# Scan stage of a macaron block: another slot table, row norms on ScalarE, a term through PSUM

**Profile.** The page is one execution under the profiler, slowest core; times in us unless marked ns, Lnnn a source line. Parts: engine busy times, 40 slices in busy tenths (PEclk is TensorE's granted clock), DMA queues, the critical chain, the costliest instruction groups (busy, mean ns, idle before and its releaser), DMA issues. The chain is left out here.

```text
span 2517.0 us, 37665 instructions
## 1 busy us (share of the span) xinstructions
PE 2151.6 (85%) x11316; PEld 1603.6 (64%) x11317; DVE 1452.3 (58%) x2126; ACT 1146.9 (46%) x1808; POOL 1453.9 (58%) x1222
## 2 busy tenths in 40 slices
PE   7999999996675787878879687887786999999998
PEld 5558999996243545445454544545454657999997
DVE  4422222222398998998999999999924422222222
ACT  2113444443456564655656566565411113444443
POOL 1174444443179787797878879788701074444443
PEclk9999999998777797988979898888887999999999
DMA  4414222223011111111111111111005413232232
GB/s 167 155 52 141 48 47 49 46 48 72 22 43 36 44 29 44 39 47 39 31 51 30 47 39 44 29 30 51 26 17 167 159 51 96 46 48 48 47 49 35
DMA packets 95580, 145.25 MB, mean 58 GB/s; under 512 B 14656, under 2 KB 70656, under 8 KB 93024
## 3 DMA queue, kind: packets, MB, share of 16 engines
q1 hardware_dynamic: 64032, 106.28, 13.0%
q0 software_dynamic: 31424, 37.53, 9.2%
HBM read 103.12 MB, written 40.65 MB: 57 GB/s over the span
## 5 line engine op out<-in xcount | busy, mean ns | idle before, releaser
L1060 POOL TENSOR_TENSOR b_dB<-b_dtz,b_Bn 128x512 f32<-128x512 f32 x512 | 647.6, 1276 | 215.7 <-DVE b_h L1486 156.8
L1486 DVE TENSOR_TENSOR_SCAN b_h<-b_dA,b_state,b_dB 128x512 f32<-128x512 f32 x512 | 643.1, 1268 | 42.3 <-ACT b_dA L1188 33.5
L1242 PE MATMUL b_pH<-const,b_h 128*128 128x128 f32 x2048 | 357.7, 308 | 268.4 <-DVE b_acc L1504 208.4
L1242 PEld LDWEIGHTS b_pH<-const,b_h 128*128 128x128 f32 x2048 | 267.6, 157 | 441.3 <-issue 189.0
L1188 ACT ACTIVATE b_dA<-b_dt,b_negA 128x512 f32<-128x512 f32 x512 | 350.9, 689 | 398.4 <-DVE b_h L1486 391.3
L1504 DVE SCALAR_TENSOR_TENSOR b_acc<-b_pH,b_C,b_acc 128x512 f32<-128x512 f32 x360 | 263.4, 732 | 50.9 <-PE b_pH L1242 50.9
L339 POOL DMA_INDIRECT out<-c_ys,c_slot_ids x71 | 112.3, 1582 | 151.1 <-DVE c_ys L728 136.5
L339 POOL DMA_INDIRECT x<-a_ys,a_slot_ids x71 | 112.5, 1584 | 150.8 <-DVE a_ys L728 136.5
L390 ACT ACTIVATE a_x_all<-Wa 128x1024 f32 x142 | 149.9, 1057 | 77.2 <-PE a_pU L514 35.4
L390 ACT ACTIVATE c_x_all<-Wc 128x1024 f32 x142 | 150.0, 1057 | 76.8 <-PE c_pU L514 34.4
L1070 POOL TENSOR_TENSOR b_acc<-b_acc,b_part 128x512 f32<-128x512 f32 x120 | 154.8, 1290 | 15.0 <-ACT b_part L1205 15.0
(11 more groups left out here) (285 smaller groups left out, 4009.2 us busy)
## 6 DMA issues: line engine op xcount, KB each, us to landing
b_Bn<-b_rows SPq DMA_DIRECT2D x128, 256.0 KB, 3.3
Wa<-moe SPq DMA_DIRECT2D x8, 1536.0 KB, 7.1
Wc<-moe SPq DMA_DIRECT2D x8, 1536.0 KB, 6.9
a_x_all<-x SPq DMA_DIRECT2D x16, 256.0 KB, 7.9
normed_a<-a_xnb SPq DMA_DIRECT2D x16, 256.0 KB, 2.1
x<-a_ys SPq DMA_DIRECT2D x16, 256.0 KB, 2.3
b_xf<-x SPq DMA_DIRECT2D x8, 512.0 KB, 3.9
b_xb<-x SPq DMA_DIRECT2D x8, 512.0 KB, 3.9
```

The costliest lines, as they stand in the source:

```text
L1060: g.tensor_tensor(dB[:, u % B_BUFS, :], dtz[:, q, k, :], Bn[:, n % 2, :], ALU.mult).then_inc(s_dB, 1)
L1242: last = t_.transpose(bank[:, i * P:(i + 1) * P], part, ident)
L1486: v_.tensor_tensor_scan(h[:, n % H_BUFS, k, :], dA[u % A_BANKS][:, :], dB[:, u % B_BUFS, :], initial=state[:, n, k:k + 1], op0=ALU.mult, o ...
```

**Timings so far.**

| what | value |
|---|---|
| time, median of 3 (lowest to highest) | 2511.73 us (2510.03 to 2513.06) |
| profiled execution's own time; its span | 2518.81 us; 2517.0 us |
| busy share of the span: PE, DVE, ACT, POOL | 85%, 58%, 46%, 58% |
| busy in 1250 to 1400 us, inside stage b: PE, DVE, ACT, POOL | 123.04, 133.86, 86.59, 119.15 us of 150 |
| last batch-norm statistics ahead of the first scan (start); first scan (start) | 623.03 us; 682.79 us |
| granted TensorE clock, mean | 0.919 |

**Task.**

```python
x = x + 0.5 * ffn(layernorm(x))                # stage a, experts
x = x + attn(layernorm(x))                     # stage b, scan
x = x + 0.5 * ffn(layernorm(x))                # stage c, experts

def attn(x):
    residual = x
    h = rmsnorm(x, norm1_w)                    # x * rsqrt(mean(x*x) + 1e-6) * w
    z = (h @ in_proj.T) * sigmoid(h @ gate_proj.T)     # 4096 x 512
    dt = softplus(z @ dt_w.T + dt_b)
    B, C = split(z @ x_proj.T)                 # 16 states each
    s[l] = exp(dt * A) * s[l-1] + dt * z * B   # for each of 512 channels x 16 states
    x = residual + (sum_n(s * C) + z * Dp) @ out_proj.T
    hn = rmsnorm(x, ffn_norm_w)
    return x + (silu(hn @ gate.T) * (hn @ up.T)) @ down.T
```

**Change tried.** The front part's row norm is no longer taken of a written layer norm. Its two normalisations (residual and hrow) become one scale and one shift for each row: GpSimd takes one power of eight columns, the vector engine makes two shifts, and ScalarE writes `hrow` and `yln` straight from `xf`. The squares, the mean and the power of the front part are gone. In the softplus the value 1 + e is written by ScalarE into the PSUM bank that held the product, and the vector engine reads it there. The slot table is new, and some waits of TensorE name another semaphore.

```diff
 AT = {
-    "statistics": 0, "variance": 1, "pow": 2, "layernorm": 3, "front_squares": 4, "front_mean": 7, "front_rms": 7,
-    "front_row": 9, "front_turn": 14, "hT": 14, "gate": (16, 20, 24, 29), "in": (18, 22, 26, 31),
-    "gate_tanh": (18, 22, 26, 31),
-    "z": (21, 25, 29, 32), "residual": 20, "C": 37, "C_copy": 39, "B": 33, "B_copy": 35,
-    "dt": (35, 37, 40, 42, 45, 48, 50, 53), "dt_exp": (39, 44, 50, 55), "dt_low": (41, 46, 52, 56), "dt_less": (42, 47, 53, 57),
-    "dt_log": (48, 57), "dt_sum": (49, 50, 58, 59), "dtz": (50, 51, 59, 60),
-    "sum_turn": (5, 6, 7, 8), "ssm": (10, 11, 12, 13), "out": (14, 15, 16, 17), "xa": (18, 20),
-    "back_squares": (21, 21), "base": (18, 20), "back_mean": 21, "back_rms": 21, "back_row": 24, "back_turn": 25,
-    "hnT": 27, "ffn_gate_product": (29, 34, 39, 44, 49, 54), "ffn_up_product": (29, 36, 41, 46, 51, 56),
-    "ffn_tanh": (31, 36, 41, 46, 51, 56), "ffn_gate": (32, 37, 42, 47, 52, 57),
-    "ffn_product": (33, 38, 43, 48, 53, 58), "down": (60, 61, 62, 63, 64, 65, 66, 67), "x2": (65, 69),
+    "statistics": 0, "variance": 1, "pow": 2, "shift": 3, "hrow": (4, 5, 6, 7), "front_turn": 11, "hT": 12,
+    "gate": (15, 19, 22, 24), "in": (18, 20, 23, 26), "gate_tanh": (17, 20, 23, 25), "z": (19, 22, 25, 28),
+    "residual": (29, 30, 32, 33), "B": 30, "B_copy": 32, "C": 34, "C_copy": 36,
+    "dt": (31, 33, 38, 40, 41, 43, 46, 48), "dt_exp": (35, 42, 48, 50), "dt_low": (37, 43, 49, 52), "dt_less": (38, 44, 50, 53),
+    "dt_log": (45, 53), "dt_sum": (46, 47, 55, 56), "dtz": (48, 49, 57, 58),
+    "sum_turn": (5, 6, 7, 8), "ssm": (9, 10, 11, 12), "out": (13, 14, 16, 17), "xa": (16, 19), "back_squares": (17, 20),
+    "base": (17, 20), "back_mean": 21, "back_rms": 21, "back_row": (23, 24, 24, 25), "back_turn": 26, "hnT": 27,
+    "ffn_gate_product": (28, 35, 39, 44, 49, 53), "ffn_up_product": (32, 37, 42, 47, 51, 55),
+    "ffn_tanh": (30, 36, 40, 46, 50, 54), "ffn_gate": (31, 37, 41, 47, 51, 55), "ffn_product": (34, 39, 44, 49, 53, 57),
+    "down": (59, 60, 61, 62, 63, 64, 65, 66), "x2": (64, 68),
 }
...
# SyncE: the load of the next xf
-                    if n == 6 and xf_load:
+                    if n == 10 and xf_load:
...
# GpSimd, front part
                 if u == AT["pow"]:
-                    pool.wait_ge(s_ve, c + 1)
-                    g.tensor_tensor(rstd[:, :], ve[:, :], nhalf[:, :], ALU.pow).then_inc(s_rstd, 1)
-                if u == AT["front_rms"]:
-                    rms(0, c)
+                    pool.wait_ge(s_ve, 2 * (c + 1))
+                    g.tensor_tensor(scale[:, :, :], ve[:, :, :], nhalf[:, :, :], ALU.pow).then_inc(s_scale, 1)
...
# ScalarE, front part
-                if u == AT["front_squares"]:
-                    act.wait_ge(s_ln, CT * (c + 1))
-                    squares(0, hrow, squares_before(0, c), range(CT))
-                if u == AT["front_row"]:
-                    act.wait_ge(s_rr[0], c + 1)
-                    for t in range(CT):
-                        a.activation(hrow[:, t, :], hrow[:, t, :], ACT.Copy, scale=rr[:, 0, t:t + 1]).then_inc(s_hrow, 1)
+                for t in range(CT):
+                    if u == AT["hrow"][t]:
+                        act.wait_ge(s_shift, 2 * (c + 1))
+                        a.activation(hrow[:, t, :], xf[:, t, :], ACT.Identity, bias=shift[:, 1, t:t + 1],
+                                     scale=scale[:, 1, t:t + 1]).then_inc(s_hrow, 1)
+                    if u == AT["residual"][t]:
+                        if not isinstance(c, int) or c > 1:
+                            act.wait_ge(s_xa, 2 * (c - 1))
+                        a.activation(yln[:, q, t, :], xf[:, t, :], ACT.Identity, bias=shift[:, 0, t:t + 1],
+                                     scale=scale[:, 0, t:t + 1]).then_inc(s_y, 1)
...
-                        a.activation(eo[:, b % 2, :], ea[:, b % 2, :], ACT.Copy, bias=1.0).then_inc(s_eo, 1)
+                        act.wait_ge(s_relu, n + 1)
+                        a.activation(pF[bank][:, :], ea[:, b % 2, :], ACT.Copy, bias=1.0).then_inc(s_eo, 1)
...
# ScalarE, back part: the four row scalings of `back_row` and the two pairs of `back_squares` by the new table
...
# TensorE: front_turn, dt (blocks 2 and 3), sum_turn
-                    wait(pe, s_ea0, EB * c)
-                    wait(pe, s_relu, EB * c)
+                    wait(pe, s_gain, EB * c)
                     if not isinstance(c, int) or c > 1:
-                        pe.wait_ge(s_ssm, EB * (c - 1))
+                        pe.wait_ge(s_ssm, EB * (c - 1) - 2)
...
-                                    pe.wait_ge(s_ea0, c * EB + b - 1)
-                                    pe.wait_ge(s_relu, c * EB + b - 1)
+                                    pe.wait_ge(s_gain, c * EB + b - 1)
...
-                            pe.wait_ge(s_ea0, fronts * EB)
-                            pe.wait_ge(s_relu, fronts * EB)
+                            pe.wait_ge(s_gain, fronts * EB)
...
# vector engine, front part
-                    v_.tensor_scalar(ve[:, :], mv[:, :, 1], LN_EPS, None, ALU.add).then_inc(s_ve, 1)
-                if u == AT["layernorm"]:
-                    dve.wait_ge(s_rstd, c + 1)
-                    wait(dve, s_hT, DC * c)
-                    normalise(hrow, s_ln)
-                if u == AT["front_mean"]:
-                    mean_square(0, c)
-                if u == AT["residual"]:
-                    if not isinstance(c, int) or c > 1:
-                        dve.wait_ge(s_xa, 2 * (c - 1))
-                    normalise(yln[:, q], s_y)
+                    v_.tensor_scalar(ve[:, 0, :], mv[:, :, 1], LN_EPS, None, ALU.add).then_inc(s_ve, 1)
+                    v_.tensor_scalar(ve[:, 1, :], mv[:, :, 1], 1.0 + RMS_EPS, LN_EPS * RMS_EPS, ALU.mult, ALU.add).then_inc(s_ve, 1)
+                if u == AT["shift"]:
+                    dve.wait_ge(s_scale, c + 1)
+                    for i in (1, 0):
+                        v_.scalar_tensor_tensor(shift[:, i, :], mv[:, :, 0], -1.0, scale[:, i, :],
+                                                op0=ALU.mult, op1=ALU.mult).then_inc(s_shift, 1)
...
                         dve.wait_ge(s_eo, c * EB + b + 1)
-                        v_.scalar_tensor_tensor(eo[:, b % 2, :], eo[:, b % 2, :], 1.0, ea[:, b % 2, :],
+                        wait(dve, s_less, c * EB + b - 1)
+                        v_.scalar_tensor_tensor(eo[:, b % 2, :], pF[DT_BANK[b]][:, :], 1.0, ea[:, b % 2, :],
                                                 op0=ALU.subtract, op1=ALU.subtract).then_inc(s_gain, 1)
```

More of the change, by code:

```diff
@@ L839, in mamba @@
         mv = sb("mv", [P, CT, 2])
-        ve = sb("ve", [P, CT])
-        rstd = sb("rstd", [P, CT])
+        ve = sb("ve", [P, 2, CT])
+        scale = sb("scale", [P, 2, CT])
+        shift = sb("shift", [P, 2, CT])
         sq = sb("sq", [P, D])
[L843 to L846, removed]
+        ssq = sb("ssq", [P, CT])
+        ms = sb("ms", [P, CT])
+        rr = sb("rr", [P, CT])
+        nhalf = sb("nhalf", [P, 2, CT])
         half1 = sb("half1", [P, DC])
@@ L883, in mamba @@
         s_ve = sem("ve")
-        s_rstd = sem("rstd")
-        s_ln = sem("ln")
+        s_scale = sem("scale")
+        s_shift = sem("shift")
         s_y = sem("y")
         s_sq = sem("sq")
-        s_ms = [sem(f"ms{i}") for i in range(2)]
-        s_rr = [sem(f"rr{i}") for i in range(2)]
+        s_ms = sem("ms")
+        s_rr = sem("rr")
         s_hrow = sem("hrow")
@@ L943, in of @@
             return u0 // EB, u0 % EB, q if 0 <= u < UNITS else 1 - q, c * UNITS + u
[L945 to L951, removed]
         def softplus(eng, g, u, c, q):
@@ L1025, in _ @@
             g = nc.gpsimd
-            g.memset(nhalf[:, :], -0.5).then_inc(s_init, 1)
+            g.memset(nhalf[:, :, :], -0.5).then_inc(s_init, 1)
             g.memset(state[:, :, :], 0.0).then_inc(s_init, 1)
             pool.wait_ge(s_init, 2)
-            def rms(side, c):
-                pool.wait_ge(s_ms[side], c + 1)
-                g.tensor_tensor(rr[:, side, :], ms[:, side, :], nhalf[:, :], ALU.pow).then_inc(s_rr[side], 1)
             def front(u, c, q):
                 if u == AT["pow"]:
-                    pool.wait_ge(s_ve, c + 1)
-                    g.tensor_tensor(rstd[:, :], ve[:, :], nhalf[:, :], ALU.pow).then_inc(s_rstd, 1)
-                if u == AT["front_rms"]:
-                    rms(0, c)
+                    pool.wait_ge(s_ve, 2 * (c + 1))
+                    g.tensor_tensor(scale[:, :, :], ve[:, :, :], nhalf[:, :, :], ALU.pow).then_inc(s_scale, 1)
             def back(u, c, q):
@@ L1048, in back @@
                 if u == AT["back_rms"]:
-                    rms(1, c)
+                    pool.wait_ge(s_ms, c + 1)
+                    g.tensor_tensor(rr[:, :], ms[:, :], nhalf[:, 0, :], ALU.pow).then_inc(s_rr, 1)
             def input_of_scan(u, c, q):
@@ L1162, in back @@
                         act.wait_ge(s_xa, 2 * c + i + 1)
[L1163 to L1168, removed]
```

(16 more changed lines are left out.)

**After the run.** Run time went down by 3.1%.

| | before | after |
|---|---|---|
| time, median (lowest to highest) | 2512.39 us (2510.03 to 2514.27) | 2433.77 us (2432.16 to 2435.47) |
| profiled execution's own time; its span | 2518.81 us; 2517.0 us | 2432.16 us; 2430.4 us |
| first scan (start) to last scan (end) | 682.79 to 1822.97 us | 679.71 to 1738.99 us |
| granted TensorE clock, mean of the span | 0.919 | 0.939 |

The ratio is 0.9688 (95% interval 0.9671 to 0.9704): 78.6 us less, where 53 were forecast.

A forecast was written before the change was run, and what follows sets the result against it. The vector engine was taken to bound the scan stage; 6.0 us of work plus 1 us of waits per chunk, 7 x 7.0 = 49 us, plus 4 us for the first front part: 2511.7 - 53 = 2458 us, range 2432 to 2484.

The forecast's parts named there:

- The vector engine bounds the scan stage: Scan stage: vector engine busy 135.6 of 148 us, so what leaves its queue leaves the time nearly one to one.
- The size of that work: Vector engine's queue, per chunk: work that leaves less work that comes, net 6.0 us.
- The normalisations: Vector engine, per chunk: four into hrow (2.9 us) and four into yln (2.8 us) go to ScalarE.
- the tiny operations that came: Vector engine, per chunk: one more tiny addition and two tiny multiplications, 0.5 us each, cost 1.5 us.
- the mean of squares that went: Vector engine, per chunk: one mean of squares leaves, 0.5 us.
- The term: Softplus correction on the vector engine: read from PSUM it takes 0.73 us instead of 1.06, 1.3 us for four.
- ScalarE has room for the norms: Scan stage: ScalarE, with 61 us idle in 148, takes over the normalisations into hrow and yln.
- The waits: Vector engine's scan-stage waits, 11 us per chunk together: 1 us goes from ScalarE's share, nothing from TensorE's.
- The first front part: Front part alone before the scans: loses a chain of squares, mean and power, an estimated 4 us.
- The way to the slower side: TensorE's front turn waits for the vector engine, clock stays 0.50, accumulation's 6.4 us wait triples: 2552 us; slower 0.08.

**Why the prediction held in its direction and missed most of the waits.**

The change brought 78.6 us (2512.39 to 2433.77, ratio 0.9688); I had forecast 53, and the time lies at the low edge of the range of 2432 to 2484. The main cause has two parts of like size, which add. The new slot table alone, with the old work, made the kernel 41.5 us faster (2471.82 us), and the moved work alone, in the old table, 34.7 us (2478.59). The product of the two ratios, 0.9693, lies inside the interval of the whole, 0.9671 to 0.9704. That the total came inside the range is partly luck: the range was wide enough to hold a term that was off by 27 us.

**The vector engine bounds the scan stage, so work taken from its queue leaves the time nearly one to one.** Held in the main. With the new work in the old table the engine was busy 46.8 us less, and the kernel 34.7 us faster, although that placement made a new wait of 18.1 us for ScalarE's squares. With only the softplus term put back into SBUF, the changed kernel took 9.5 us more, for 10.3 us more of busy time. In the new table all the moved work together gave 38.1 us (2471.82 to 2433.77) for 46.9 us of busy time, or 43.1 without the excess of one term of 4.49 us: between four fifths and nine tenths, as the wait for TensorE's transposes grew from 5.5 to 15.4 us with the shorter queue.

**The size of that work: 6.0 us per chunk, 42 for seven chunks.** About right. It was 46.9 us between the two traces, and 39.6 without the excess of two instructions. The normalisations were 40.6 us (5.8 per chunk, forecast 5.7), the tiny operations that came cost 1.5 us per chunk as forecast, and the mean of squares that went 0.7 (forecast 0.5). The term was 14.0 us between the two traces (28 instructions, 1.18 to 0.68 us) against 9.2. But two of the 28 took 4.34 and 4.53 us in the profiled execution of the kernel before, and 0.69 and 0.87 us at the same places of a kernel that differed from it only in doubled transposes; with those the term is 6.7 us. The stretch from which I took 1.06 us for one held one of the two. Without them the sum of the parts is 39.6 of work, 34.0 of idle time and 5.7 outside the scans, 79.3 us beside the 78.6 of the medians.

**Why the term is cheaper from PSUM.** Both its inputs lay in SBUF while GpSimd worked. The same instruction took 0.69 us in the lone first front part, where GpSimd does nothing, and beside it 1.18 us on average, or 0.93 without the two long ones. In the changed kernel, with one input in PSUM, it took 0.68 us beside GpSimd, and 1.08 us with nothing changed but that input put back into SBUF. The Trainium skill, page "SBUF — State Buffer", section "Who interferes with whom", says that a VectorE instruction with two SBUF inputs contends with a GpSimd instruction that reads SBUF, and that one with at most one SBUF input doesn't, outside the 2-port performance modes; for the term the trace agrees. The normalisations, which read one tile from SBUF, got dearer beside GpSimd too (0.41 to 0.82 us); no row shows the mode in which they ran.

**ScalarE has room for the norms.** Held: it took over eight instructions of 0.59 us per chunk, gave up four squares and four row scalings, and was busy 658.4 us in the scan stage before and after.

**The waits: 1 us per chunk from ScalarE, nothing from TensorE.** This is the step that failed, and the term of the sum that was mis-sized: 7 us forecast, 34.0 us measured between the traces (idle time 87.0 to 53.0 us). The wait for TensorE's transposes, for which I had put zero, fell from 45.6 to 15.4 us; that for ScalarE's decay fell by 13.1 us. I had tied the transposes' wait to the granted clock, which falls to 0.50 in the thin slots, and reasoned that the new table leaves these slots thin. The clock did stay low: with the new table and the old work it was 0.58 in slots 4 to 8 of chunk 2 and 0.51 in slots 12 to 16, against 0.50 and 0.54 before. And yet the wait for transposes fell from 45.6 to 5.5 us in that kernel. So the clock was the wrong handle for most of the wait. With TensorE's transposes doubled in the thin slots instead, the clock of the slots behind them rose from 0.50 to 0.61 and from 0.85 to 1.00, and the time stayed the same (2511.55 against 2513.29 us): the wait for transposes fell by 8.8 us and that for ScalarE's decay rose by 9.2. The Trainium skill, page "TensorE: Matmul & The Clock Gate", section "Why this matters for your kernels", advises to keep TensorE without idle gaps between bursts, lest its clock drop; the trace agrees on the drop (TensorE was busy 1.77 of 4.98 us ahead of the stretch at 0.50), and here the time didn't follow.

What made the wait is the order in TensorE's queue. Its timeline in the kernel before, from slot 14 of chunk 2 on (start, duration, engine, line, what, count):

```profile
989.65 1.12 PE L1242 MATMUL b_pH<-const,b_h 128*128 128x128 f32 x4 [1.38 <-DVE b_acc L1504]
990.56 1.92 PE L1242 MATMUL b_pF<-const,b_hrow 128*128 128x128 f32 x8
992.27 3.52 PE L1317 MATMUL b_pK<-w_out_w,b_z 128*128 128x256 f32 x8
...
998.23 1.88 PE L1263 MATMUL b_pF<-b_hT,w_gate_w 128*128 128x512 f32 x4
999.95 1.89 PE L1317 MATMUL b_pK<-w_out_w,b_z 128*128 128x256 f32 x8
1001.67 0.60 PE L1242 MATMUL b_pH<-const,b_h 128*128 128x128 f32 x4
1002.11 1.89 PE L1317 MATMUL b_pK<-w_out_w,b_z 128*128 128x256 f32 x8
1003.84 0.60 PE L1242 MATMUL b_pH<-const,b_h 128*128 128x128 f32 x4
```

and the vector engine's at the end of the same stretch:

```profile
1000.95 1.27 DVE L1486 TENSOR_TENSOR_SCAN b_h<-b_dA,b_state,b_dB 128x512 f32<-128x512 f32 x1
1004.56 0.75 DVE L1504 SCALAR_TENSOR_TENSOR b_acc<-b_pH,b_C,b_acc 128x512 f32<-128x512 f32 x1 [2.34 <-PE b_pH L1242]
```

From 989.65 us on TensorE has no gap. It makes the front turn, four groups of out products and the first gate product, and the four transposes that the vector engine needs next (0.60 us) stand behind each of them in the queue. Those that start at 1003.84 us, at full clock, end a wait of 2.34 us of the vector engine. With the transposes of slots 7 to 15 doubled the same wait was 2.33 us. The new table takes the front turn out of this run, into slot 11, and puts the out products of slots 14 and 15 with a gate product into 13 to 15. The positions of slots 9 to 28 alone gave 24.2 us and cut the wait for transposes from 45.6 to 20.6 us; the front turn with its copies and the sums ahead of it alone gave 9.2 us. A part of the 24.2 is no wait: the residual's normalisations took 5.7 us less with other neighbours. The remaining 17 us of the table lie in its later rows by difference only. How much of the whole the lower clock still costs stays open.

**The first front part: 4 us.** 3.1 us: the chain of squares, mean and power went, but the one power of eight columns takes 1.67 us there where the first of the two powers took 1.04, and two shifts follow it.

**The way to the slower side: TensorE waits for the vector engine at its front turn and its clock stays low.** The wait exists and is small, 3.7 us over five chunks, in slots where TensorE had room (busy 4.4 of 8.7 us in slots 8 to 11 of chunk 2); the mean clock rose, from 0.86 to 0.90 in the scan stage.

**What to carry to other kernels.**

In a pipeline of in-order queues, read two things for each stretch: what the bounding engine does, and what stands in the other engines' queues ahead of the small product it waits for. A wait for a short instruction is by itself no sign of a slow engine or a low clock; where the releasing engine has no gap ahead of it, list its queue, and count the neighbours that could stand elsewhere. A new order and less work are separate gains that can be tested apart with two kernels, and here they added. And before a mean from one profile goes into a sum, look at its longest single instructions: here two of 28 made 7.3 us of it.

**What the runs showed of the hardware.**

- Instructions of the vector engine get dearer by their neighbours. In the kernel before a normalisation of 256 columns took 0.41 us alone and from 0.40 to 1.36 us beside GpSimd (0.82 on average for hrow). The term with both inputs in SBUF took 0.69 us alone and, beside GpSimd, 0.90 us on average in three kernels whose table is the old one from slot 30 on, 0.93 us in the kernel before without its two long ones, and 1.08 us in the new table.
- Twice in the trace of the kernel before, a term with both inputs in SBUF lasted 4.34 and 4.53 us while GpSimd ran three instructions back to back, and ended only in the 0.7 us in which GpSimd itself waited for it.
- With the same instructions, the order alone moved busy time by 5.7 us (the residual's normalisations, 0.75 to 0.55 us on average).
- On ScalarE a pass over 256 columns took 0.59 us with scale and shift read per row, against 0.49 us with the scale alone. The Trainium skill, page "ScalarE: Activation LUTs", section "What ACT_TABLE_LOAD costs", states about 93 ns for each such operand; the trace has 97 ns (589 less 492).
- GpSimd's power took 1.02 us for 4 columns and 1.65 us for 8, so one call for both norms costs 0.39 us less than two (2 x 1.02 less 1.65).
